# Local attention: products of queries and keys and of values alternated by input tile at the end of a turn

### What does this kernel compute?

```python
DIM = 128; DEPTH = 6; HEADS = 16; DIM_HEAD = 64; WINDOW = 32
def attn_layer(x, Wqkv, qs, ksc, Wo):
    b, n, _ = x.shape
    qkv = x @ Wqkv
    q, k, v = jnp.split(qkv, 3, -1)
    sh = lambda t: t.reshape(b, n, HEADS, DIM_HEAD).transpose(0, 2, 1, 3)
    q, k, v = (sh(q), sh(k), sh(v))
    q = l2norm(q) * qs
    k = l2norm(k) * ksc
    freqs, scale = rotary_tables(n)
    cos, sin = (jnp.cos(freqs), jnp.sin(freqs))
    q = q * cos * scale + rotate_half(q) * sin * scale
    inv = 1.0 / scale
    k = k * cos * inv + rotate_half(k) * sin * inv
    out = local_attention(q, k, v)      # each window of 32 queries sees 64 keys
    out = out.transpose(0, 2, 1, 3).reshape(b, n, INNER)
    return out @ Wo
for i in range(DEPTH):
    x = attn_layer(shift_tokens(x), Wqkv[i], q_scale[i], k_scale[i], Wo[i]) + x
    x = ffn_layer(shift_tokens(x), ln_g[i], ln_b[i], W1[i], b1[i], W2[i], b2[i]) + x
```

### What does the change do?

The products of queries and keys leave the start of a turn, where they had lag 2, and stand at its end with lag 1, which is the same unit one turn earlier by count. There they alternate with the products of values by input tile t; the products of queries and keys come first within a tile. Their wait for `rotated` and, for the first pair of a sequence, the wait for `xT_ready` stand ahead of both, and `front` now comes before the products of values. Each stage's signal is given by its product on the last tile. The other engines' programs are as they were.

```diff
                 def turn(b0, m, k, has, reused, ahead):
 
-                    if has(2):
-                        u, hp, a = place(b0, k, 2)
-                        slot = (k - 2) % 16 // 8
-                        if reused(2, 2):
-                            pe.wait_ge(rotated, u - 1)
-                        for t in range(TPS):
-                            mm = pe.matmul(bank[a][:, t * 2 * P:(t + 1) * 2 * P], xT[:, slot, t * P:(t + 1) * P], w[:, hp, 0:2 * P],
-                                           start=True, stop=True)
-                        mm.then_inc(qk_made, 1)
                     if has(6):
...
                         mm.then_inc(attended, 1)
-                    if has(0):
-                        u, hp, a = place(b0, k, 0)
-                        slot = k // 8 % 2
-                        if hp == 0:
-                            pe.wait_ge(xT_ready, BS + sequence_of(b0, k, 0) + 1)
-                        for t in range(TPS):
-                            mm = pe.matmul(VA[:, t * P:(t + 1) * P], xT[:, slot, t * P:(t + 1) * P], w[:, hp, 2 * P:3 * P],
-                                           start=True, stop=True)
-                        mm.then_inc(v_made, 1)
                     if k % 8 == 5 and ahead and has(0):
 
                         if has(5):
                             pe.wait_ge(qkT_ready, place(b0, k, 5)[0] + 1)
                         front(sequence_of(b0, k, 0) + 1)
+                    if has(1):
+                        u, hp, a = place(b0, k, 1)
+                        if reused(1, 2):
+                            pe.wait_ge(rotated, u - 1)
+                    if has(0) and place(b0, k, 0)[1] == 0:
+                        pe.wait_ge(xT_ready, BS + sequence_of(b0, k, 0) + 1)
+                    for t in range(TPS):
+                        if has(1):
+                            qk_slot = (k - 1) % 16 // 8
+                            made = pe.matmul(bank[a][:, t * 2 * P:(t + 1) * 2 * P], xT[:, qk_slot, t * P:(t + 1) * P], w[:, hp, 0:2 * P],
+                                             start=True, stop=True)
+                            if t == TPS - 1:
+                                made.then_inc(qk_made, 1)
+                        if has(0):
+                            v_slot, v_pair = k // 8 % 2, place(b0, k, 0)[1]
+                            mm = pe.matmul(VA[:, t * P:(t + 1) * P], xT[:, v_slot, t * P:(t + 1) * P], w[:, v_pair, 2 * P:3 * P],
+                                           start=True, stop=True)
+                            if t == TPS - 1:
+                                mm.then_inc(v_made, 1)
```

### Where does the old version spend its time?

How to read it: one execution, slowest core, us unless ns; L and a number is a source line. 1 busy time by engine, 2 the same in 40 slices (tenths; PEclk the granted TensorE clock), 3 DMA queues, 4 the chain that set the end, 5 groups by cost and what they waited for, 6 DMA issues and landing times. The chain is left out here.

```text
span 6354.2 us, 216931 instructions
## 1 busy us (share of the span) xinstructions
PE 5636.0 (89%) x81715; PEld 4619.0 (73%) x81736; DVE 4406.7 (69%) x10812; ACT 3388.2 (53%) x9489; POOL 2576.8 (41%) x2581
## 2 busy tenths in 40 slices
PE   5855589978998999899989998999999959898988
PEld 2243456657887888788878877887788758898988
DVE  6648466668886888688868886887788753333333
ACT  2624246655664666466646665665566524444444
POOL 0000034436773777377737763775477500000000
PEclk9975789999998999899989999999999988898989
DMA  0000000002221222122212221222122200000000
GB/s 14 1 8 3 14 1 1 1 5 79 65 65 42 65 65 66 42 65 66 66 43 65 65 59 49 66 66 67 42 65 65 58 18 1 15 0 15 0 15 13
DMA packets 258354, 241.77 MB, mean 38 GB/s; under 512 B 57536, under 2 KB 251600, under 8 KB 254688
## 3 DMA queue, kind: packets, MB, share of 16 engines
q1 hardware_dynamic: 257632, 230.97, 13.6%
HBM read 39.92 MB, written 2.10 MB: 7 GB/s over the span
## 5 line engine op out<-in xcount | busy, mean ns | idle before, releaser
L1684 POOL TENSOR_TENSOR w_rope<-w_by_cos,w_by_sin 128x512 f32<-128x512 f32 x768 | 976.4, 1271 | 70.5 <-DVE w_by_sin L1616 70.5
L1678 POOL TENSOR_TENSOR w_unit<-w_rope,w_inv_norm 128x512 f32<-128x512 f32 x768 | 800.8, 1043 | 277.6 <-issue 228.6
L1512 PE MATMUL banks<-w_w,w_xT 128*128 128x256 f32 x3072 | 798.2, 383 | 14.2 <-DVE w_by_sin L1616 14.2
L1730 ACT COPY w_v<-banks 128x256 f32<-128x256 f32 x768 | 285.8, 372 | 971.3 <-PE banks L1591 971.3
L1615 DVE TENSOR_TENSOR w_by_cos<-banks,w_cos 128x512 f32<-128x512 f32 x768 | 531.0, 691 | 271.9 <-ACT w_square L1701 266.2
L1668 POOL TENSOR_TENSOR w_prob_n<-w_prob,w_inv_total 128x256 f32<-128x256 f32 x768 | 480.3, 625 | 532.5 <-DVE w_inv_total L1651 523.5
L2206 ACT ACTIVATE m_hid<-banks,m_bias 128x256 f32<-128x256 f32 x1024 | 429.1, 470 | 383.1 <-PE banks L2173 376.6
L1512 PEld LDWEIGHTS banks<-w_w,w_xT 128*128 128x128 f32 x3072 | 527.7, 192 | 60.4 <-DVE w_by_sin L1616 19.8
L2236 DVE SCALAR_TENSOR_TENSOR x<-banks,m_comb,x 128x128 f32 (+1 forms) x512 | 156.0, 346 | 586.0 <-PE banks L2183 586.0
L1591 PE MATMUL banks<-w_w,w_xT 128*128 128x128 f32 x3072 | 549.1, 302 | 7.8 <-ACT w_xT L1692 5.0
L1581 PEld LDWEIGHTS banks<-w_probT,w_v_win 64*64 64x64 f32 x24576 | 430.9, 135 | 129.1 <-issue 129.0
(11 more groups left out here) (432 smaller groups left out, 11566.0 us busy)
## 6 DMA issues: line engine op xcount, KB each, us to landing
w_v_win<-w_v SPq DMA_DIRECT2D x2688, 64.0 KB, 2.0
w_v_win<-w_v SPq DMA_DIRECT2D x384, 32.0 KB, 1.9
w_w<-in_r_w SPq DMA_DIRECT2D x7, 1536.0 KB, 6.4
m_w<-in_m_w SPq DMA_DIRECT2D x8, 1024.0 KB, 5.8
w_wo<-in_r_wo SPq DMA_DIRECT2D x7, 1024.0 KB, 8.1
g_w<-in_g_w SPq DMA_DIRECT2D x6, 384.0 KB, 3.1
out_x<-x SPq DMA_DIRECT2D x1, 2048.0 KB, 8.7
g_w<-in_g_w SPq DMA_DIRECT2D x6, 192.0 KB, 3.0
```

Source lines behind the costliest of these rows:

```text
L1512: mm = pe.matmul(bank[a][:, t * 2 * P:(t + 1) * 2 * P], xT[:, slot, t * P:(t + 1) * P], w[:, hp, 0:2 * P], start=True, stop=True)
L1678: nc.gpsimd.tensor_tensor(unit[:, a].rearrange("p (g f) -> p g f", f=HD2), rope[:, a].rearrange("p (g f) -> p g f", f=HD2), inv_norm[:, a, ...
L1684: nc.gpsimd.tensor_tensor(rope[:, a], by_cos[:, a], by_sin[:, a], ALU.add).then_inc(roped, 1)
```

### How fast was the old version?

| what | value |
|---|---|
| time, median of 3 runs | 6350.7 us (6348.31 to 6354.74) |
| the profiled execution: its time, its span | 6356.03 us, 6354.2 us |
| granted TensorE clock, mean of the span | 0.933 of full speed |
| busy: TensorE, VectorE, ScalarE, GpSimd | 5636.0, 4406.7, 3388.2, 2576.8 us |
| 2910 to 3410 us: TensorE, VectorE, ScalarE, GpSimd busy | 470.56, 404.55, 297.48, 299.81 of 500.00 us |
| eight turns in a row, from one sequence's `front` to the next | 3002.27 to 3033.76 us: 31.49 us |

### What did the forecast say?

TensorE bounded each 3.85 us turn before; the change was to make a 4.45 us loop of waits the bound. Adding 468 us over 768 turns, less about 60 us, gave 6755 us, between 6620 and 6860 us.

### Faster or slower?

Run time went up by 7.4%.

| kernel | median, us | lowest to highest | ratio to the kernel before (95% interval) |
|---|---|---|---|
| before | 6350.22 | 6348.31 to 6354.74 | 1 |
| after the change | 6822.19 | 6820.1 to 6823.27 | 1.0742 (1.0723 to 1.076) |

The account below looks back on a forecast made before the run.

Parts of the forecast that it names:

- The step for the loop: In each ordinary attention turn, waits from the last value through ScalarE and VectorE back to TensorE take 4.45 us.
- The step for the turn with the transposes: In one turn of eight, ScalarE also copies the turned input twice before the square, 0.38 us each: 5.2 us.
- The sum: Over eight attention turns, 7 x 4.45 + 5.2 = 36.4 us against 31.5 us: 468 us over 768 turns.
- The step that missed: In stretches where TensorE already ran slower, part of the loss is given back: about 60 us taken off.
- The other side: In TensorE's pair, given slack, short passes hide weight loads: 0.12 us a turn, 90 us, for 6261 us; faster 0.04.

### Why was the prediction right in its cause and missed a term?

The forecast was 6755 us (6620 to 6860 us) and slower with a chance of 0.94; the kernel took 6822 us.

**The main cause, shown.** The slowdown of 472 us comes from a loop of waits. The change puts the products of values behind the wait for `rotated`, and so closes a loop of one turn: last value, ScalarE's copies of v, attT and probT, the next turn's square, VectorE's two rotations, the wait for them on TensorE, and again the pair of products. In the kernel after, this loop measures 4.42 us (0.04 + 0.80 + 0.66 + 0.61 + 0.68 + 0.06 + 1.57), and so does the turn, where TensorE's own work needed 3.85 us. Three runs of changed kernels show it from three sides:

- with the values put ahead of the wait, the turn was 3.86 us and the kernel took 6370 us;
- with TensorE's changed program kept and the copies of v and attT moved behind the square on ScalarE, the turn was 3.85 us and the kernel took 6335 us;
- with the values alternated ahead of the queries and keys within a tile, both still behind the wait, the last value ended 0.43 us sooner, the turn shrank by 0.44 us to 3.98 us, and the kernel took 6521 us.

**Alternation was not the cost.** With both groups whole, behind the same wait, the kernel took 6825 us with a turn of 4.41 us, the same as with alternation.

**The step for the loop was right.** The prediction had named this loop and put it at 4.45 us: 2.78 us from the last value to the end of the second rotation, read from the kernel before, 0.1 us for the signal (measured 0.06 us) and 1.57 us for the pair (measured 1.57 us). The 2.78 us could be carried over because none of its parts waited for anything else in the kernel before: ScalarE had idled 1.45 us ahead of the copy of v.

**The step for the turn with the transposes held, but a second path is as long.** In one turn of eight ScalarE also copies the turned input, twice, ahead of the square. The forecast for that turn was 5.2 us; from the mask product behind one pair (3316.14 us) to that behind the next (3321.30 us) it was 5.16 us. The second rotation ends at 3319.84 us there and the pair starts at 3319.89 us, as the prediction's path has it. But TensorE had itself waited 1.24 us for the two copies ahead of its own transposes. By its own work it would have come to the pair at about 3319.86 us, 0.60 us behind the start of the group ahead. Which of the two ways ended last the rows do not tell, and both run through the two copies.

**The sum came close partly by luck.** Eight turns were put at 36.4 us and took 36.25 us in the mean, against 31.54 us before. Over 96 sequences that difference alone gives 452 us. The other 20 us are lost in the first and last turns of each layer, which the sum of 468 us counted as ordinary ones.

**The step that missed: 60 us taken off.** From the 468 us about 60 us were taken since TensorE "already ran slower" in some stretches, where the longer turn would cost less. This moved the forecast from 6818 us to 6755 us; the measured cost is 472 us. The trace of the kernel before shows no such stretch within the turns, neither a lower clock nor a longer turn. Full stretches of eight turns took 31.47 to 31.59 us all through, and from the first to the last copy of v of each layer the mean granted clock was 1.00. Windows of 30 us around the seam between an attention and its feed-forward, kernel before (columns: window and length, then busy time and instructions of TensorE, its weight loads, VectorE, ScalarE, GpSimd, then granted clock, DMA share, GB/s):

```profile
1930.00:1960.00 30.00, 27.36 (x703) 22.22 (x699) 24.19 (x62) 17.57 (x54) 20.11 (x23) 1.00 0.22 54
1960.00:1990.00 30.00, 17.69 (x123) 14.48 (x124) 14.09 (x60) 7.60 (x18) 2.02 (x4) 0.60 0.25 93
1990.00:2020.00 30.00, 30.00 (x188) 27.39 (x187) 19.62 (x57) 15.23 (x44) 4.55 (x7) 1.00 0.00 1
...
2050.00:2080.00 30.00, 18.88 (x162) 15.22 (x161) 16.08 (x33) 11.72 (x32) 10.90 (x10) 0.83 0.22 57
2080.00:2110.00 30.00, 28.42 (x598) 23.48 (x597) 26.88 (x65) 19.79 (x63) 22.15 (x25) 1.00 0.27 69
```

GpSimd is busy 20 us or more of 30 us where the turns of the attention run, and there the clock is 1.00. In these windows it falls, to a mean of 0.60 and of 0.83, at the seams, where TensorE is busy 17.69 and 18.88 of 30 us. The mean of 0.933 over the span before (0.936 after) is made there and in the other sublayers, 0.79 between 500 and 1100 us. Read by stretch, the clock gives no reason to take anything off.

**The other side was priced on a misreading.** The prediction's case for a faster kernel was that, had the loop slack, alternation would hide the weight loads of the short passes, 0.12 us a turn and 90 us in all. The four short passes (128 columns) of the values start within 0.55 us, and this was read as 0.137 us each, of which 0.03 us would hide behind a long pass. The rows of the kernel after show what the 0.55 us are: four spacings of 0.11 us and once about 0.1 us for the opening of the group behind the narrow 64x64 products. Whichever product comes first pays it: two passes of queries and keys take 0.70 us there and 0.60 us further on. The pair takes 1.41 us to the start of the next product both ways (3009.98 to 3011.39 us before, 3305.88 to 3307.29 us after), so alternation earns nothing in an ordinary turn. The forecast of the loop did not suffer, as it used the same 0.55 us in sum. In the trace each weight load is recorded with 0.19 us, and loads in a row start 0.11 us apart. The Trainium skill, page TensorE: Matmul & The Clock Gate, section LDWEIGHTS (loading the stationary operand), puts a load at its columns divided by 1.2, in ns, so 107 ns for 128 columns. The spacing of 0.11 us agrees with that figure and the recorded 0.19 us does not. That the load sets the spacing of the short passes is not shown, since half of a long pass's 0.216 us is 0.108 us as well.

### What carries over to other kernels?

Before moving products behind a wait on an in-order engine, follow what the moved product releases, through every in-order engine, until the wait that now stands ahead of it. If the chain comes back within one turn and is longer than the busy engine's own work, its length is the new turn, however much slack each link had before (4.42 us here against 3.85 us). Where such a loop binds, what ends last in the group and the place of a copy on another engine change the time: here by 0.44 us and by 0.57 us a turn, with the same products on TensorE. And read the granted clock in the stretch where the change acts, not as the mean of the span.

### What did the runs show of the hardware that was not expected?

A full-array pass in 32-bit floats behind 32 passes of 64x64 tiles starts a group that is 0.10 to 0.11 us longer, for 256-column products (0.70 against 0.60 us for two passes) and for 128-column products alike (0.49 against 0.38 us, with the values first in the alternation). Behind the transposes of `front`, which are full-array too, the group does not pay it; the transposes in their place take 0.43 us for two against 0.38 us elsewhere. In the kernel after, the rows of the loads show a difference: at the opening the first load starts together with its product (3305.88 us), and for the next group it starts 0.21 us ahead (product at 3306.41 us). With the two copies moved on ScalarE, where nothing is waited for there, load and product at the opening start together too (2929.20 and 2929.21 us).

```profile
3305.87 0.30 PEld L1590 LDWEIGHTS banks<-w_w,w_xT 128*128 128x128 f32 x2 [0.39 <-DVE w_by_sin L1617]
...
3306.20 0.41 PEld L1596 LDWEIGHTS banks<-w_w,w_xT 128*128 128x128 f32 x2
```

So the opening pass has a load ahead of it that nothing hides. Whether that is the whole of the 0.1 us, and why the load is not started sooner, no run here shows.
